# One ScalarE instruction for the squares, logarithms and roots of both layer norms, and a new order of work

### What is the reference?

```python
x = depthwise_conv3x3(x, kernel * mask) + x          # x: (32, 56, 56, 128), mask zeroes the centre tap
shortcut = x
y = roll(layer_norm(x, norm1_w, norm1_b), (-3, -3))
q, k, v = windows(y) @ qkv_w.T                       # 64 windows of 49 tokens an image, 8 heads of 16
attn = softmax(q @ k.T * 16 ** -0.5 + bias + mask)   # bias from a small network on relative positions
x = shortcut + roll(unwindow(attn @ v) @ proj_w.T + proj_b, (3, 3))
z = layer_norm(x, norm2_w, norm2_b)
x = x + gelu(z @ fc1_w.T + fc1_b) @ fc2_w.T + fc2_b  # 128 -> 512 -> 128, exact gelu
```

### What does the change do?

The squares of the first norm of strip n and of the second norm of strip n - 3 become one ScalarE instruction over two neighbouring PSUM banks; so do the logarithms and the roots. The buffers and semaphores of the two norms are joined, nearly all PSUM banks are given out anew, with other waits to guard them, and every engine gets another order within its step. The transposes take 113 of the 128 rows of the probabilities (two windows of 49 at 0 and 64) instead of all. VectorE loses the hand-written order of its first steps; the inner table is built ahead of its first use. TensorE gets more warming products at the start.

```diff
@@ -34,9 +35,10 @@
 HALO_ROWS = SIDE + 4
 IN, X0S, VS, SOFTS, X1S, GELUS = 3, 4, 4, 2, 2, 1
 TAPS = [(dy, dx) for dy in range(3) for dx in range(3) if (dy, dx) != (1, 1)]
-BANK = {"centre_1": 4, "variance_1": 1, "product_q": 2, "product_k": 0, "product_v": 5, "transposes_0": 6,
-        "transposes_1": 4, "prob_by_v": 0, "projection": 6, "centre_2": 3, "variance_2": 7, "fc1_0": 6,
-        "fc1_1": 4, "fc1_2": 7, "fc1_3": 7, "fc2": 5}
+BEHIND, JOINT = 3, STRIPS + 3
+BANK = {"centre_1": 3, "variance_1": 0, "product_q": 2, "product_k": 6, "product_v": 7, "transposes_0": 0,
+        "transposes_1": 6, "prob_by_v": 4, "projection": 1, "centre_2": 4, "variance_2": 1, "fc1_0": 6,
+        "fc1_1": 7, "fc1_2": 0, "fc1_3": 5, "fc2": 5}
 
 
 COLUMNS = (("taps", 9), ("proj_b", 1), ("norm1_w", 1), ("norm1_b", 1), ("norm2_w", 1), ("norm2_b", 1),
...
@@ -224,17 +223,25 @@
         fc1_mm = [sem(f"fc1_mm{n}") for n in range(HB)]
         fc2_mm = sem("fc2_mm")
 
-        def after(eng, which, value):
+        def after(eng, which, value, most=STRIPS):
 
             if value > 0:
-                eng.wait_ge(which, min(value, STRIPS))
-
-        def on(operation, n):
-
-            if 0 <= n < STRIPS:
+                eng.wait_ge(which, min(value, most))
+
+        def on(operation, n, most=STRIPS):
+
+            if 0 <= n < most:
                 operation(n)
 
-        STEPS = STRIPS + 74
+        def both(n):
+
+            return slice(0 if n < STRIPS else 1, 2 if n >= BEHIND else 1)
+
+        def two_norms(name, n):
+            s = both(n)
+            return ps_all[:, BANK[name] + s.start:BANK[name] + s.stop, 0:TOK]
+
+        STEPS = STRIPS + 9
...
@@ -429,26 +437,25 @@
             act.wait_ge(set_consts, 1)
             act.wait_ge(b_v_ready, 1)
 
-            def square_1(n):
-                act.wait_ge(xc1_mm, n + 1)
-                act.activation(sq1[:], ps("centre_1"), ACT.Square).then_inc(sq1_ready, 1)
-
-            def log_1(n):
-                act.wait_ge(var1_mm, n + 1)
-                act.activation(lnv1[:], ps("variance_1"), ACT.Ln, bias=eps[:]).then_inc(lnv1_ready, 1)
-
-            def root_1(n):
-                act.wait_ge(lnv1_ready, n + 1)
-                act.activation(rstd1[:], lnv1[:], ACT.Exp, scale=-0.5).then_inc(rstd1_ready, 1)
+            def squares(n):
+                after(act, xc1_mm, n + 1)
+                after(act, xc2_mm, n - 2)
+                act.activation(sq[:, both(n), :], two_norms("centre_1", n), ACT.Square).then_inc(sq_ready, 1)
+
+            def logs(n):
+                after(act, var1_mm, n + 1)
+                after(act, var2_mm, n - 2)
+                act.activation(lnv[:, both(n), :], two_norms("variance_1", n), ACT.Ln, bias=eps[:]).then_inc(lnv_ready, 1)
+
+            def roots(n):
+                act.wait_ge(lnv_ready, n + 1)
+                act.activation(rstd[:, both(n), :], lnv[:, both(n), :], ACT.Exp, scale=-0.5).then_inc(rstd_ready, 1)
 
             def high_1(n):
                 act.wait_ge(y_ready, n + 1)
                 act.activation(y_r[:, 0, :], y[:], ACT.Copy).then_inc(y_hi, 1)
 
             def copy_q(n):
-                if n == 0:
-                    square_1(1)
-                act.wait_ge(q_mm, n + 1)
                 act.activation(q[:, n % 2, 0:TOK], ps("product_q"), ACT.Identity, scale=SCALE, bias=b_q[:])\
                    .then_inc(q_ready, 1)
...
@@ -541,30 +536,26 @@
                 act.preload_act_table_set("natural_log_exp_and_others")
 
             def step(t):
-                on(log_1, t - 3)
-                on(copy_k_odd, t - 4)
-                on(root_1, t - 3)
-                on(high_2, t - 6)
-                on(copy_prob_t_0, t - 5)
-                on(gelu_set, t - 6)
-                on(copy_prob_t_1, t - 5)
-                on(gelu_2, t - 6)
-                on(high_1, t - 3)
-                on(gelu_0, t - 6)
-                on(gelu_1, t - 6)
-                on(gelu_3, t - 6)
-                on(attention, t - 5)
-                on(log_exp_set, t - 5)
-                on(copy_v_even, t - 3)
-                on(exponentials_0, t - 4)
-                on(copy_q, t - 3)
-                on(square_2, t - 5)
-                on(exponentials_1, t - 4)
-                on(copy_k_even, t - 3)
-                if t != 3:
-                    on(square_1, t - 2)
-                on(log_2, t - 5)
-                on(root_2, t - 5)
+                on(copy_k_odd, t - 7)
+                on(copy_prob_t_0, t - 8)
+                on(high_2, t - 9)
+                on(copy_prob_t_1, t - 8)
+                on(high_1, t - 6)
+                on(gelu_set, t - 9)
+                on(attention, t - 8)
+                on(gelu_3, t - 9)
+                on(gelu_0, t - 9)
+                on(gelu_1, t - 9)
+                on(gelu_2, t - 9)
+                on(log_exp_set, t - 8)
+                on(exponentials_0, t - 7)
+                on(squares, t - 5, JOINT)
+                on(copy_v_even, t - 6)
+                on(exponentials_1, t - 7)
+                on(copy_k_even, t - 6)
+                on(logs, t - 5, JOINT)
+                on(roots, t - 5, JOINT)
+                on(copy_q, t - 6)
 
             for t in range(STEPS):
...
             def tap_0(n):
+                after(dve, conv_done, n - 1)
                 dve.wait_ge(x_loaded[n % IN], 16 * (n // IN + 1))
                 tap(n, 0).then_inc(tap_done[0], 1)
 
@@ -686,7 +678,6 @@
                 tap(n, 3).then_inc(tap_done[3], 1)
 
             def tap_4(n):
-                dve.wait_ge(tap_done[3], n + 1)
                 tap(n, 4).then_inc(tap_done[4], 1)
 
             def tap_5(n):
...
             def normalise_1(n):
-                dve.wait_ge(rstd1_ready, n + 1)
-                dve.tensor_tensor(by_window(y[:]), windows(ps("centre_1")), windows(rstd1[:]), ALU.mult).then_inc(y_ready, 1)
+                dve.wait_ge(rstd_ready, n + 1)
+                dve.tensor_tensor(by_window(y[:]), windows(ps("centre_1")), windows(rstd[:, 0, :]), ALU.mult).then_inc(y_ready, 1)
 
             def copy_v_odd(n):
                 if n == 0:
@@ -716,6 +707,7 @@
 
             def add_table(n):
                 if n == 0:
+                    inner_table()
                     dve.wait_ge(table_ready, 1)
                 dve.wait_ge(s_mm, n + 1)
...
             def normalise_2(n):
-                dve.wait_ge(rstd2_ready, n + 1)
-                dve.tensor_tensor(z[:], ps("centre_2"), rstd2[:], ALU.mult).then_inc(z_ready, 1)
+                dve.wait_ge(rstd_ready, n + 4)
+                dve.tensor_tensor(z[:], ps("centre_2"), rstd[:, 1, :], ALU.mult).then_inc(z_ready, 1)
...
@@ -773,59 +765,30 @@
                                          op0=ALU.add, op1=ALU.add).then_inc(out_ready, 1)
 
             def step(t):
-                on(normalise_2, t - 6)
-                on(inverses_1, t - 5)
-                on(tap_5, t - 2)
-                on(residual_2, t - 7)
-                on(normalise_1, t - 3)
-                on(tap_6, t - 2)
-                on(add_table, t - 4)
-                on(tap_7, t - 2)
-                on(maxima_0, t - 4)
+                on(maxima_1, t - 6)
+                on(tap_2, t - 2)
+                on(sums_0, t - 6)
+                on(tap_4, t - 3)
+                on(inverses_0, t - 6)
+                on(tap_5, t - 3)
+                on(sums_1, t - 6)
+                on(inverses_1, t - 6)
+                on(tap_6, t - 3)
+                on(copy_v_odd, t - 5)
+                on(normalise_1, t - 4)
+                on(normalise_2, t - 7)
+                on(tap_7, t - 3)
                 on(tap_0, t - 1)
-                on(maxima_1, t - 4)
+                on(residual_2, t - 8)
+                on(add_table, t - 5)
+                on(tap_3, t - 2)
+                on(maxima_0, t - 5)
                 on(tap_1, t - 1)
-                on(residual_1, t - 5)
-                on(copy_v_odd, t - 3)
-                on(sums_0, t - 4)
-                on(tap_2, t - 1)
-                on(tap_3, t - 1)
-                on(inverses_0, t - 4)
-                on(tap_4, t - 1)
-                on(sums_1, t - 4)
+                on(residual_1, t - 6)
 
             offset_features()
             dve.wait_ge(columns_in, 16)
-            for t in range(3):
-                step(t)
-            tap_5(1)
-            normalise_1(0)
-            tap_6(1)
-            tap_7(1)
-            tap_0(2)
-            tap_1(2)
-            copy_v_odd(0)
-            tap_2(2)
-            tap_3(2)
-            tap_4(2)
-            inner_table()
-            tap_5(2)
-            normalise_1(1)
-            tap_6(2)
-            add_table(0)
-            tap_7(2)
-            maxima_0(0)
-            tap_0(3)
-            maxima_1(0)
-            tap_1(3)
-            copy_v_odd(1)
-            sums_0(0)
-            tap_2(3)
-            tap_3(3)
-            inverses_0(0)
-            tap_4(3)
-            sums_1(0)
-            for t in range(5, STEPS):
```

(103 more changed lines are left out.)

### What did one profiled run look like?

How to read it: one execution, slowest core, us unless ns; L and a number is a source line. 1 busy time by engine, 2 the same in 40 slices (tenths; PEclk the granted TensorE clock), 3 DMA queues, 4 the chain that set the end, 5 groups by cost and what they waited for, 6 DMA issues and landing times.

```text
span 509.4 us, 15827 instructions; the slowest of 8 cores (507.7 to 509.4 us)
## 1 busy us (share of the span) xinstructions
PE 487.3 (96%) x6888; PEld 363.4 (71%) x6888; DVE 460.9 (90%) x679; ACT 456.7 (90%) x750; POOL 312.6 (61%) x208
## 2 busy tenths in 40 slices
PE   7876899999999999999999999999999999999886
PEld 7665577777777777777777777777777777777653
DVE  6898899999999999999999999999999999986621
ACT  3425999999999999999999999999999999999974
POOL 4136777666766676666766676667666676665530
PEclk9687999999999999999999999999999999999999
DMA  7350122222221122222211221222211220000000
GB/s 184 100 185 6 58 93 77 63 79 80 78 76 31 69 91 65 77 79 78 79 62 38 76 93 62 78 79 79 77 50 49 79 91 1 19 19 18 17 17 33
DMA packets 18692, 34.21 MB, mean 67 GB/s; under 512 B 1803, under 2 KB 16830, under 8 KB 18622
## 3 DMA queue, kind: packets, MB, share of 16 engines
q1 hardware_dynamic: 18622, 33.19, 20.4%
HBM read 26.68 MB, written 6.43 MB: 65 GB/s over the span
## 4 chain that ended last, share of the span: by engine, by line
PE 75%; DVE 15%; issue 3%; POOL 3%; DMA 1%; ACT 1%; POOLq 0%; SPq 0%; ACTq 0%; DVEq 0%
PE ps_all L889 11%; PE ps_all L879 5%; PE ps_all L922 5%; DVE acc L660 5%; PE ps_all L976 4%; PE ps_all L970 4%; PE ps_all L1024 4%; PE ps_all L901 3%; PE ps_all L897 3%; PE ps_all L980 3%; PE ps_all L984 3%; PE ps_all L1035 3%; PE ps_all L1028 3%; PE ps_all L1031 3%; PE ps_all L997 2%
## 5 line engine op out<-in xcount | busy, mean ns | idle before, releaser
L660 DVE SCALAR_TENSOR_TENSOR acc<-x_in,columns_sb,acc 128x392 f32<-128x392 f32 (+1 forms) x192 | 133.6, 696 | 1.5
L360 POOL TENSOR_TENSOR prob<-soft,inv_den 128x784 f32<-128x784 f32 x32 | 56.7, 1771 | 74.5 <-DVE inv_den L744 74.5
L344 POOL TENSOR_TENSOR y_r<-y,y_r 128x392 fp32r<-128x392 f32 x32 | 33.9, 1061 | 77.9 <-ACT y_r L446 77.9
L889 PE MATMUL ps_all<-late_sb,prob 128*128 128x128 f32 x512 | 70.0, 281 | 2.8 <-POOL prob L360 1.5
L889 PEld LDWEIGHTS ps_all<-late_sb,prob 128*128 128x128 f32 x512 | 58.4, 143 | 19.3 <-issue 6.9
L365 POOL TENSOR_TENSOR prob<-soft,inv_den 128x784 f32<-128x784 f32 x32 | 55.4, 1731 | 13.8 <-DVE inv_den L754 13.8
L723 DVE TENSOR_TENSOR soft<-ps_all,table 128x1568 f32<-128x1568 f32 x32 | 57.3, 1789 | 5.5 <-PE ps_all L879 3.5
L348 POOL TENSOR_TENSOR soft<-soft,neg_max 128x784 f32<-128x784 f32 x32 | 58.0, 1814 | 4.1 <-DVE neg_max L728 4.1
L353 POOL TENSOR_TENSOR soft<-soft,neg_max 128x784 f32<-128x784 f32 x32 | 57.5, 1798 | 0.0
L370 POOL TENSOR_TENSOR z_r<-z,z_r 128x392 fp32r<-128x392 f32 x32 | 42.1, 1316 | 10.7 <-ACT z_r L511 10.7
L541 ACT ACT_TABLE_LOAD x32 | 41.1, 1283 | 0.6
(11 more groups left out here) (147 smaller groups left out, 1331.5 us busy)
## 6 DMA issues: line engine op xcount, KB each, us to landing
x_in<-in_x SPq DMA_DIRECT2D x28, 756.0 KB, 4.8
out_y<-y_out SPq DMA_DIRECT2D x32, 196.0 KB, 1.9
x_in<-in_x SPq DMA_DIRECT2D x4, 924.0 KB, 5.2
late_sb<-in_late SPq DMA_DIRECT2D x1, 640.0 KB, 5.3
qkv_centre_sb<-in_qkv_centre SPq DMA_DIRECT2D x1, 256.0 KB, 7.2
wmask<-in_win_mask SPq DMA_DIRECT2D x1, 196.0 KB, 11.0
bias_q<-rel_rows SPq DMA_DIRECT2D x7, 10.7 KB
bias_q<-bias_q SPq DMA_DIRECT2D x1, 75.0 KB
```

The lines of the kernel that those rows point to most:

```text
L360: pool.tensor_tensor(prob[:, n % 2, 0 * ROWS_H:1 * ROWS_H, 0:N], half_of_soft(n, 0), per_row(inv_den, 0), ALU.mult).then_inc(prob_ready[0], 1)
L660: return dve.scalar_tensor_tensor(out=sums, in0=src(dy, dx), scalar=scale, in1=sums, op0=ALU.mult, op1=ALU.add)
L889: ins = pe.transpose(to[:, p * 128:(p + 1) * 128], prob[:, n % 2, m:m + 2, :].rearrange("q e k -> q (e k)"), ident)
```

### How long did it take before?

| | before |
|---|---|
| time, median of 3 runs (lowest to highest) | 510.88 us (510.7 to 511.35) |
| the profiled execution: time | 511.2 us |
| its span, slowest core (all cores) | 509.4 us (507.7 to 509.4) |
| busy share of the span: PE, PEld, DVE, ACT, POOL | 96%, 71%, 90%, 90%, 61% |
| chain that ended last: PE, DVE, issue, POOL, ACT | 75%, 15%, 3%, 3%, 1% |
| mean DMA rate | 67 GB/s |

### What did the forecast say?

Three engines were all but full and TensorE gave least: 0.2 us from transposes and 0.25 from gaps made 14.35 into 13.9 us a strip. Over some 29 strips, 510.9 - 13 + 1 = 499 us, range 490 to 511.

### Did it help?

The edit cost 3.5% of the run time.

| | before | after |
|---|---|---|
| time, median of 4 runs (lowest to highest) | 511.06 us (510.7 to 511.35) | 529.08 us (528.39 to 529.93) |
| ratio, 95% interval | | 1.0354 (1.0339 to 1.037) |
| span of the slowest core (all cores) | 509.4 us (507.7 to 509.4) | 526.8 us (519.2 to 526.8) |
| first addition of the table, median of the cores | 30.7 us | 39.3 us |

A forecast was written before the change was run, and what follows sets the result against it.

The forecast's parts named there:

- the sum: Whole kernel: 14.35 - 0.45 = 13.9 us a strip, 13 us less over some 29 full strips, 1 us added: 499 us.
- The start: First strips: fill and drain about as deep; hand-made VectorE start gone and table built later, 1 us added.
- The step: Steady stretch, per strip: from 14.35 us to 13.9 us, set by the engine that gives least.
- TensorE gives least: Steady stretch: of three nearly full engines TensorE saves least, about 0.45 us a strip, and so sets the gain.
- the transposes: TensorE, two bursts of about 1 us: reading 113 columns instead of 128 saves 12%, some 0.2 us.
- the place where it had waited for the copy of the transposed probabilities: TensorE: small gaps, such as this 0.32 us wait, add about 0.25 us of saving.
- ScalarE's saving: Joint squares, logarithms and roots save 0.66 us a strip by durations, nearer 0.5 because neighbours overlap.
- VectorE's waits: First tap, 1.32 us beside a GpSimd instruction, an estimated 0.5 undisturbed; reordering can save 0.5 to 1 us of such waits.
- The other side: Joint instructions tie two strips into a loop of about 12.5 us; stretched to 14.6, about 518 us; slower given 0.16.

### Why was the prediction wrong?

It forecast 499 us, 12 less than before; measured were 529.1, 18 more, and the way was wrong.

**Main cause.** TensorE ran out of instructions, and the start grew. On the slowest core the stops take 12.5 us of the steady stretch (1.3 of it are products at the lower clock right behind the longest one), and the sixth addition of the table to the scores comes 11.7 us later; against these 24 us stand 5 us from shorter undisturbed steps (25 times 0.2) and 2 us at the end.

**The stops: missing from the sum.** The forecast counted busy times and waits between engines. It had no term for the arrival of instructions. The new order puts the scores and the product of probabilities and v side by side, 256 products and weight loads in 1.9 us, while the instructions arrive in packets of 16 KB, about 250 of them, and TensorE goes on only 2.2 to 3.1 us after such a packet starts:

```profile
263.63 0.91 PE L932 MATMUL ps_all<-prob_t,v 128*32 128x49 f32 x60
...
266.13 0.28 PE L932 MATMUL ps_all<-prob_t,v 128*32 128x49 f32 x4 [1.59 <-issue]
```

Stops of 1.2 to 1.9 us stand at the same four places on all eight cores, and the 25 steps of a core are longer by just what its stops last. The places are 631 products apart, five packets by the estimate, while three steps are 636 products, so that the stop wanders through the step as a count of instructions would have it and no semaphore could. With the second product behind three of the four fc1 products (1.8 us from the scores) the stops fell from 6.8 to 12.5 us in all to at most 1.0; behind two (1.2 us), to between 1.0 and 5.1. So the burst is needed for these stops, as the runs show. Strips being loaded and stored at that moment are needed too, by the traces alone: in three kernels with the burst 92 cases with such transfers all have a stop, and 52 without have none. That TensorE waits for the fetch itself is read from the packets' times and the spacing. The Trainium skill, "Runtime: NRT & Kernel Launch", section "Instruction fetch mechanics", states blocks of 16 KiB or 256 instructions, and that the cost of crossing a boundary is "mostly hidden". The trace agrees with the size; in a burst as dense as this one, with transfers under way, the cost was not hidden.

**The start: forecast +1 us, measured +11.7.** The forecast took fill and drain to have about the same depth, and did not look at what the new lists make the first strips wait for. After the change:

```profile
28.70 0.63 DVE L648 SCALAR_TENSOR_TENSOR acc<-x_in,columns_sb 128x392 f32<-128x392 f32 x1 [5.18 <-DMA x_in<-in_x]
...
33.69 0.57 DVE L699 TENSOR_TENSOR y<-ps_all,rstd 128x392 f32<-128x392 f32 x1
...
35.37 3.96 DVE L271 TENSOR_TENSOR table<-bias_q,wmask 128x392 f32<-128x392 f32 x4
39.36 1.79 DVE L715 TENSOR_TENSOR soft<-ps_all,table 128x1568 f32<-128x1568 f32 x1
```

The first tap of strip 3 stands ahead of the normalisation of strip 1 and waits 5.18 us for its load. The scores of strip 0 wait for that normalisation, by the new banks, and the table is built when its first user is already due. With both put right the first addition came at 35.6 us instead of 39.3 (medians of the cores) and the sixth 3.2 us earlier. The rest, 8 to 9 us, was not taken apart by a run. The traces show two pieces of it, again as medians. The first centring starts at 17.6 us even then, instead of 14.3: three taps of strip 1, the first of which waits 1.48 us for its load on the slowest core, now stand among the last taps of strip 0. The first product of q starts at 28.2 us instead of 22.2: ahead of it now stand the centring of strip 1 and 16 warming products. The first addition is then still 4.9 us late. And the first two steps after the change are longer than before, 16.7 and 15.7 us against 15.1 and 13.4; in them TensorE idles for the probabilities, at a mean granted clock of 0.70 and 0.82 against 0.73 and 0.94 before (it changes there between 1.2 and 2.4 GHz):

```profile
51.07 3.45 PE L852 MATMUL ps_all<-late_sb,prob 113*128 113x113 f32 x16 [3.07 <-POOL prob L368]
54.44 1.58 PE L842 MATMUL ps_all<-k,q 32*49 32x98 f32 x64
```

The scores of strip 1 stand behind all 16 transposes of strip 0, and by the new banks they must wait for the copy of the first half of these.

**The step: forecast 13.9 us, measured 14.15 when undisturbed.** That TensorE gives least held: in an undisturbed step after the change it is busy throughout, ScalarE for 13.61 and VectorE for 13.05 of 14.15 us. From start to start of its products the transposes gave 0.17 us (forecast 0.2), and the place where it had waited for the copy of the transposed probabilities 0.25 (forecast 0.25). Some new changes of order took 0.06 back, so that its products alone make 13.99 us. What the sum left out is a wait that the joining itself makes: the joint square needs the second centring too, and so the first variance comes late.

```profile
255.03 0.93 PE L943 MATMUL ps_all<-x,qkv_centre_sb 128*128 128x392 f32 x2
...
256.05 0.83 ACT L443 ACTIVATE sq<-ps_all 128x784 f32<-128x784 f32 x1 [0.30 <-PE ps_all L943]
...
256.68 0.34 PE L878 MATMUL ps_all<-y_r,wqk_r 128*128 128x392 f32 x1
...
256.93 0.30 PEld L866 LDWEIGHTS ps_all<-sq,mean_w 128*128 128x128 f32 x2 [0.24 <-ACT sq L443]
256.93 0.93 PE L866 MATMUL ps_all<-sq,mean_w 128*128 128x392 f32 x2
...
257.69 0.82 PE L947 MATMUL ps_all<-sq,mean_w 128*128 128x392 f32 x2
```

With the norms apart in the same order:

```profile
267.97 0.34 PE L883 MATMUL ps_all<-y_r,wqk_r 128*128 128x392 f32 x1
...
268.15 0.82 PE L871 MATMUL ps_all<-sq,mean_w 128*128 128x392 f32 x2
...
268.81 0.82 PE L952 MATMUL ps_all<-sq,mean_w 128*128 128x392 f32 x2
```

From the product before the variance to the variance it is 0.25 us joined and 0.18 apart, from there to the next product 0.76 and 0.66. That is 0.17 us a step in the medians, on every core; the other intervals of the step add up to 13.14 to 13.16 us in both kernels. With the product of probabilities and v behind two or three of the four fc1 products instead of right behind the scores the step was 14.4 and 14.6 us: 0.26 us more by changes between float32 and the type of the fc1 products, and behind three 0.18 more, as the projection waits.

**ScalarE's saving: near its size, and worth nothing.** Forecast was about 0.5 us a strip; ScalarE's busy time in an undisturbed step fell from 14.01 to 13.61 us. The joint square, logarithm and root take 0.83, 0.91 and 0.86 us, two of each back to back 0.90, 1.05 and 0.95 (means), 0.31 us more. But TensorE sets the step, and joined, the square waits for two strips. With the norms apart in the same order the step was 14.0 us instead of 14.15 and the kernel took 524.1 us: joining costs 1% here.

**VectorE's waits: right.** Before, each first tap from 100 us on begins with a GpSimd instruction under way and takes 1.31 us (median); after the change none does, and it takes 0.63 (the estimate for an undisturbed tap was 0.5). Per undisturbed step VectorE's busy time fell by 1.0 us, of the 0.5 to 1 forecast. VectorE has 13.75 us of idle time in 150, against 2.3 in 143.5 before. It is no longer near to filling the step. The Trainium skill, "SBUF — State Buffer", section "Who interferes with whom", states that a VectorE instruction with two inputs in SBUF contends with a GpSimd instruction that reads SBUF, and that the order of issue decides which one is blocked; these traces agree: a tap that begins under a GpSimd instruction ends 0.4 to 0.5 us after it.

**The transposes: right.** Eight of them take 0.94 us instead of 1.09, two bursts a strip.

**The other side.** The loop between strips that the joint instructions make was named as the strongest way to be slower, at 14.6 us a step and 518 us. In the steady stretch it shows on TensorE only as the 0.17 us ahead of the first variance and in it; the kernel became slower for reasons that were not named.

### What carries over to other kernels?

Where a page shows all engines full, list the intervals from start to start on the one that gives least: they tell a wait from work, product by product, where its busy time does not. Joining two small instructions can lengthen its step by making one wait for the later of two inputs. Count the instructions too: two bursts of small products side by side, with transfers under way, can outrun the instruction fetch. It shows as an "issue" gap at the same instruction on every core, a fixed number of instructions apart and not at a fixed place of the step. A reordered pipeline should be read once through its first strips, in each engine's list, for operations that stand behind a load that has not landed.

### What was not expected of the hardware?

TensorE stopped for up to 2.5 us in the midst of products without a semaphore, at places 631 products apart, and on the slowest core once for so long (2.32 us idle) that the granted clock of the 3.4 us behind it was 0.50, the lower of its two levels; that step took 18.4 us. Each of these stops had the strips' transfers during the packet of instructions or in the 3 us ahead of it. Splitting a group of fc1 products by one of float32 cost about 0.26 us a step in changes of type.
